# A graph network's edge layer by one-hot products per node block, with the edge terms scattered ahead of time

## What was changed

The edge layer now works per destination block like the other passes. Its edge terms (attributes times `We_edge`) are computed for all groups in the binning stage and stored to DRAM in edge order. The binning stage also computes for each edge the row of its slot (`edge_at`) and clears a slot-ordered table `attr_cells` of 98 x 128 x 26 rows. During the mean, sage1 and sage2 passes the stored terms are loaded back and GpSimd scatters them to the slot-ordered table, one indirect DMA for 128 edges. The new edge pass gathers the node terms with fp32 one-hot products of 64 columns, adds the slot-ordered edge terms, applies the ReLU, splits the result into three bf16 terms and sums them by destination with the second one-hot product. `We_out` is folded into the stacked matrix of the node product. The copies of a block's own rows move from GpSimd to VectorE, and the binning one-hots shrink from 104 to 102 columns.

The scatter plan, and the loads and scatters in `cell_pass`:

```diff
+HOT = NT + QUAD
+RANKS = 512 // HOT
+EDGE_QUADS = QUADS + 1
+EDGE_ROWS = NT * P * EDGE_QUADS
+EDGE_BATCHES = ((0, 7), (7, 13), (13, 19), (19, 25))
+SCATTER = {"mean": (0, 80), "sage1": (80, 139), "sage2": (139, NG)}
...
+            for n, g in enumerate(range(first_group, end_group)):
+                pool.wait_ge(attr_in[n % 2], (n // 2 + 1) * 16)
+                for t in range(LAST_TILES if g == NG - 1 else GROUP):
+                    at_tile = g * GROUP + t
+                    pool.indirect_dma_start(
+                        k.attr_cells[:, :],
+                        bass.IndirectOffsetOnAxis(ap=k.edge_at[:, at_tile:at_tile + 1].bitcast(I32), axis=0),
+                        attr[n % 2][:, t * D:(t + 1) * D], None).then_inc(scattered[n % 2], 16)
...
+                if not reverse and j == 0:
+                    dve.sem_inc(go)
+                    own_from = k.h if layer in ("sage2", "both") else k.x
+                    dve.tensor_copy(both_rows[:, :, 0:D], t3(column(own_from, c * CW, CW))).then_inc(summed, 1)
```

The binning stage: attribute products on TensorE, copies and stores on ScalarE, clears on the sync queue, slot rows on VectorE:

```diff
+            def attr_products(i, u):
+                for g, b, n in groups(i, u):
+                    pe.wait_ge(attr_in[b], n * 16 + 16)
+                    after(pe, attr_copied, g)
+                    pe.sem_inc(go)
+                    attr_matmuls(pe, k, ps_attr, attr[b]).then_inc(attr_mm, 1)
+
             def body(i):
                 for u in range(QUAD):
+                    attr_products(i, u)
                     rank_products(i, u)
...
+            def attr_rows(i, u):
+                for g, b, n in groups(i, u):
+                    act.wait_ge(attr_mm, g + 1)
+                    after(act, attr_out[b], n * 16)
...
+                    act.copy(done[b].rearrange("p (q h f) -> p h q f", h=2, f=D),
+                             ps_attr[:, :].rearrange("p (h q f) -> p h q f", h=2, f=D)[:, :, 0:GROUP // 2, :]
+                             ).then_inc(attr_copied, 1)
...
+                    act.dma_start(edge_rows[rows, :], done[b]).then_inc(attr_out[b], 16)
...
+            def clear(i, u):
+                s, rows = i * QUAD + u, P * EDGE_QUADS
+                part = (k.attr_cells[s * rows:(s + 1) * rows, :] if isinstance(s, int) else
+                        k.attr_cells[bass.ds(s * rows, rows), :])
+                sp.dma_start(part.rearrange("(p q) f -> p (q f)", p=P), zeros).then_inc(zeroed, 16)
...
+                dve.tensor_scalar(above, span[u][:, 0, :], block_iota[:, u, 0:1], None, ALU.is_ge
+                                  ).then_inc(mask_step, 1)
...
+                dve.scalar_tensor_tensor(member[u], span[u][:, 0, :], block_iota[:, u, HOT - 1:HOT], above,
+                                         ALU.is_le, ALU.mult).then_inc(mask_step, 1)
...
+                dve.scalar_tensor_tensor(at_value, place[b], float(EDGE_QUADS), span[u][:, 6, :], ALU.mult, ALU.add
+                                         ).then_inc(at_step, 1)
+                dve.scalar_tensor_tensor(inside, place[b], CELL - 0.5, member[u], ALU.is_le, ALU.mult
+                                         ).then_inc(at_step, 1)
+                first = dve.value_load(starts[0:1, bass.ds(s, 1)], min_val=0, max_val=TILES - SPAN)
...
+                dve.tensor_tensor(at_value, at_value, inside, ALU.mult).then_inc(at_step, 1)
...
+                dve.tensor_tensor(window, window, at_value, ALU.add).then_inc(at_added, 1)
+                dve.wait_ge(at_added, s + 2)
```

The edge pass, new (`edge_pass` is removed):

```diff
+def edge_cells(nc, k, table):
...
+        rows16 = [piece(ROW // 2).bitcast(BF16) for _ in range(2)]
+        hot = [piece(ROW) for _ in range(2)]
...
+            for d in range(NT):
+                after(sp, hot_ready, 2 * (d - 1))
+                sp.dma_start(rows16[d % 2], k.src_rows[d:d + 1, :].to_broadcast([P, ROW])).then_inc(rows_in[d % 2], 16)
+                after(sp, added, (d - 1) * n_batch)
+                sp.dma_start(attr[d % 2],
+                             k.attr_cells[d * P * EDGE_QUADS:(d + 1) * P * EDGE_QUADS, :].rearrange(
+                                 "(p q) f -> p (q f)", p=P)).then_inc(attr_in[d % 2], 16)
...
+            def remainder(n):
+                pool.wait_ge(high, n + 1)
+                after(pool, lowed, n - 2)
+                pool.tensor_tensor(t3(rest[n % 3][:, 0:width(n)]), t3(raw[n % 3][:, 0:width(n)]), term(n, 0),
+                                   ALU.subtract).then_inc(rested, 1)
+
+            def lowest(n):
+                pool.wait_ge(middle, n + 1)
+                pool.tensor_tensor(term(n, 2), t3(rest[n % 3][:, 0:width(n)]), term(n, 1), ALU.subtract
+                                   ).then_inc(lowed, 1)
...
+            def hot_half(d, half):
+                if half == 0:
+                    dve.wait_ge(rows_in[d % 2], 16 * (d // 2 + 1))
+                    after(dve, gathered, n_batch * (d - 1))
+                cols = slice(half * (ROW // 2), (half + 1) * (ROW // 2))
+                dve.tensor_scalar(hot[d % 2][:, cols], rows16[d % 2][:, cols], k.lane1[:, 0:1], None, ALU.is_equal
+                                  ).then_inc(hot_ready, 1)
...
+            def add(d, j):
...
+                dve.wait_ge(gathered, n + 1)
+                after(dve, rested, n - 2)
...
+                dve.tensor_tensor(raw[n % 3][:, 0:wide], ps_rows[n % 4][:, 0:wide],
+                                  attr[d % 2][:, lo * D:hi * D], ALU.add).then_inc(added, 1)
...
+            def rectify(n):
+                act.wait_ge(added, n + 1)
+                after(act, segmented, n - 2)
+                part = raw[n % 3][:, 0:width(n)]
+                act.activation(part, part, ACT.Relu).then_inc(rectified, 1)
+                act.wait_ge(rectified, n + 1)
+                act.copy(term(n, 0), t3(part)).then_inc(high, 1)
+
+            def middles(n):
+                act.wait_ge(rested, n + 1)
+                act.copy(term(n, 1), t3(rest[n % 3][:, 0:width(n)])).then_inc(middle, 1)
...
+            def gather(n):
+                d, j = divmod(n, n_batch)
+                lo, hi = EDGE_BATCHES[j]
+                pe.wait_ge(hot_ready, 2 * (d + 1))
+                after(pe, added, n - 3)
+                for q in range(lo, hi):
+                    at = (q - lo) * D
+                    for c in range(QUAD):
+                        cell = QUAD * q + c
+                        rows = min(cell, NT - 1)
+                        mm = pe.matmul(ps_rows[n % 4][c * CELL:(c + 1) * CELL, at:at + D],
+                                       hot[d % 2][:, cell * CELL:(cell + 1) * CELL],
+                                       k.h[:, rows * D:(rows + 1) * D], start=True, stop=True)
+                mm.then_inc(gathered, 1)
...
+                for q in range(lo, hi):
+                    mm = pe.matmul(out, pick[d % 2][:, :, 1 + SPILLS + q], parts[n % 3][:, q - lo, :],
+                                   start=False, stop=False)
...
+            for n in range(batches + 2):
+                if n < batches:
+                    gather(n)
+                if n >= 2:
+                    segment(n - 2)
```

More of the change, by code:

```diff
@@ L133, in alloc @@
     k.block_at = sb("block_at", [P, BLOCKS])
-    k.stack = {m: sb(f"stack_{m}", [P, D]) for m in ("mean", "sage1", "sage2", "both")}
+    k.stack = {m: sb(f"stack_{m}", [P, D]) for m in ("mean", "sage1", "sage2", "edge", "both")}
     k.spill_at = sb("spill_at", [P, 2 * SPILLS], I32)
+    k.spill_edge = sb("spill_edge", [P, SPILLS], I32)
     k.spill_of = sb("spill_of", [P, 2 * SPILLS])
@@ L280, in _ @@
                 dve.tensor_copy(tile[0:D, :], mat(k, spec["self"][0]))
-                dve.tensor_copy(tile[D:P, :], mat(k, spec["agg"], D))
+                if layer != "edge":
+                    dve.tensor_copy(tile[D:P, :], mat(k, spec["agg"], D))
             link(dve.tensor_tensor(dist, dst_all.rearrange("p (g t) -> p g t", t=GROUP),
@@ L332, in sort_stage @@
         go, step, pe_done, fetched = sem("s_go"), sem("s_step"), sem("s_pe_done"), sem("s_fetched")
+        attr_in = [sem(f"s_attr_in{b}") for b in range(4)]
+        attr_out = [sem(f"s_attr_out{b}") for b in range(4)]
+        attr_mm, attr_copied, zeroed, zero_ready = (
+            sem("s_attr_mm"), sem("s_attr_copied"), sem("s_zeroed"), sem("s_zero_ready"))
+        mask_step, at_step, at_added = sem("s_mask_step"), sem("s_at_step"), sem("s_at_added")
         src, dst, next_dst = (k.h[:, n * TILES:(n + 1) * TILES].bitcast(I32) for n in range(3))
         temps = [k.yw[:, n * TILES:(n + 1) * TILES] for n in range(5)]
[L336 to L339, removed]
+        fields = k.room[:, 0:7 * TILES].rearrange("p (f t) -> p f t", f=7)
+        key, low_src, low_dst, other, self_slot, edge_id, home = (fields[:, f, :] for f in range(7))
+        assert 7 * TILES <= NP + WINDOW
+        spilled = k.bench[:, SPAN * HOT // 2:SPAN * HOT // 2 + BLOCKS * SPAN]
+        attr = [k.h[:, b * GROUP * D:(b + 1) * GROUP * D] for b in range(4)]
+        done = [k.h[:, (4 + b) * GROUP * D:(5 + b) * GROUP * D] for b in range(4)]
```

(108 more changed lines are left out.)

440 lines of the change are left out of this document (246 added, 194 removed).

## The program it belongs to

```python
def _L2_gnn_ref(h, e, W1, b1, W2, b2, W3, b3, edge_index):
    src, dst = (edge_index[0], edge_index[1])
    msg_input = jnp.concatenate([h[src], e], axis=-1)
    hidden = jax.nn.relu(msg_input @ W1 + b1)
    messages = hidden @ W2 + b2
    agg = jax.ops.segment_sum(messages, dst, num_segments=h.shape[0])
    h_new = jax.nn.relu(jnp.concatenate([h, agg], axis=-1) @ W3 + b3)
    return h_new
...
edge_index = jnp.stack([src, dst])
x = _layernorm(x + _L0_gnn_ref(x, ..., src, dst), axis=-1)                 # mean
x = _layernorm(x + _L1_gnn_ref(x, edge_index, ...), axis=-1)               # sage1, sage2
x = _layernorm(x + _L2_gnn_ref(x, edge_attr_64, ..., edge_index), axis=-1) # edge
x = _layernorm(x + _L3_gnn_ref(x, src, dst, L3_gnn_W), axis=-1)            # bwd, both
return x
```

## The kernel as it stood

| | us |
|---|---|
| median of 3 runs | 7224.24 |
| lowest, highest | 7221.29, 7246.4 |
| the profiled execution | 7248.47 |
| its span in the trace | 7246.6 |

### Its profile

How to read it: one execution, slowest core, us unless ns; L and a number is a source line. 1 busy time by engine, 2 the same in 40 slices (tenths; PEclk the granted TensorE clock), 3 DMA queues, 4 the chain that set the end, 5 groups by cost and what they waited for, 6 DMA issues and landing times. The chain is left out here.

```text
span 7246.6 us, 192738 instructions
## 1 busy us (share of the span) xinstructions
PE 4953.7 (68%) x75735; PEld 3896.2 (54%) x75735; DVE 3650.9 (50%) x9138; ACT 2708.4 (37%) x3960; POOL 2978.7 (41%) x3969
## 2 busy tenths in 40 slices
PE   1444444488883999798975655555556659998888
PEld 0222222266662777577754555555555547776776
DVE  4666666666657555555542222222222246665655
ACT  0000000266653777666630000000000028886666
POOL 3999999600002000100017777777777750000000
PEclk9666666699996999899976666566665669999999
DMA  3000000133322444333322222222222224433333
GB/s 47 6 6 6 6 6 6 40 111 107 111 88 74 135 135 135 105 107 110 112 64 53 52 54 54 54 54 53 52 54 54 54 55 143 143 142 120 125 122 105
DMA packets 410021, 554.25 MB, mean 76 GB/s; under 512 B 289377, under 2 KB 292641, under 8 KB 409334
## 3 DMA queue, kind: packets, MB, share of 16 engines
q1 hardware_dynamic: 282692, 475.10, 20.4%
q0 software_dynamic: 53600, 54.86, 4.0%
q10 hardware_dynamic: 73042, 14.13, 1.0%
HBM read 520.42 MB, written 17.33 MB: 74 GB/s over the span
## 5 line engine op out<-in xcount | busy, mean ns | idle before, releaser
L1650 ACT CAST room<-c_ps_rows 128x768 bf16<-128x768 f32 (+1 forms) x3080 | 2329.6, 804 | 967.5 <-PE c_ps_rows L1678 923.1
L1008 POOL DMA_INDIRECT bench<-table_pre,idx x1661 | 1632.0, 983 | 595.0 <-issue 486.1
L1678 PE MATMUL c_ps_rows<-yw_nm,room 128*32 128x192 bf16 (+1 forms) x49000 | 1468.4, 254 | 519.0 <-DVE room L1558 419.7
L1700 PE MATMUL c_ps_sum<-room 128*128 128x192 bf16 (+1 forms) x12250 | 1487.2, 260 | 10.3 <-issue 8.4
L1678 PEld LDWEIGHTS c_ps_rows<-yw_nm,room 128*32 128x32 bf16 x49000 | 969.4, 97 | 855.9 <-issue 456.4
L1700 PEld LDWEIGHTS c_ps_sum<-room 128*128 128x128 bf16 x12250 | 1152.4, 148 | 254.8 <-issue 248.7
L906 PE MATMUL ps_attr<-mats,yw_nm 64*128 64x64 f32 x3328 | 408.3, 419 | 903.4 <-DVE yw_nm L914 894.5
L1561 DVE TENSOR_TENSOR room<-bench 128x3584 bf16<-128x3584 bf16 x490 | 993.6, 2028 | 0.0
L914 DVE TENSOR_TENSOR yw_nm<-ps_attr,bench 128x512 f32<-128x512 f32 x208 | 143.8, 692 | 1504.1 <-DMA bench<-table_pre,idx 1504.1
L906 PEld LDWEIGHTS ps_attr<-mats,yw_nm 64*128 64x128 f32 x3328 | 375.4, 321 | 967.4 <-issue 967.4
L1072 ACT ACTIVATE yw_nm<-yw_nm 128x512 f32<-128x512 f32 x208 | 131.0, 630 | 1854.1 <-DVE yw_nm L914 1854.1
(11 more groups left out here) (300 smaller groups left out, 4706.8 us busy)
## 6 DMA issues: line engine op xcount, KB each, us to landing
room<-cell_src_rows SPq DMA_DIRECT2D x392, 800.0 KB, 4.3
room<-cell_dst_rows SPq DMA_DIRECT2D x98, 800.0 KB, 4.3
yw_nm<-in_attr SPq DMA_DIRECT2D x208, 256.0 KB, 2.8
bench<-table_pre,idx POOLq DMA_INDIRECT x1661
yw_nm<-room SPq DMA_DIRECT2D x100, 60.0 KB, 2.3
idx<-in_cols SPq DMA_DIRECT2D x208, 8.0 KB
first<-in_first SPq DMA_DIRECT2D x208, 0.5 KB
table_x<-x_nm SPq DMA_DIRECT2D x14, 224.0 KB, 2.4
```

The lines of the kernel that those rows point to most:

```text
L1008: pool.indirect_dma_start(k.gath[b][:, t, 0:D], None, table[0:NP, :], bass.IndirectOffsetOnAxis(ap=k.idx[b][:, t:t + 1], axis=0)).then_inc ...
L1650: act.copy(got[m % 4][:, 0:BATCH * wide].rearrange("p (a c) -> p a c", a=2), ps_rows[m % 2][:, :].rearrange("p (a c) -> p a c", a=2)[:, :, ...
L1678: mm = pe.matmul(ps_rows[m % 2][c * CELL:(c + 1) * CELL, at:at + wide], hot[d % 2][:, cell * CELL:(cell + 1) * CELL], k.parts3[:, cell, 0: ...
L1700: mm = pe.matmul(out, pick[d % 2][:, :, 1 + SPILLS + q], got[m % 4][:, s * wide:(s + 1) * wide], start=False, stop=q == QUADS - 1)
```

## Measured

Run time went down by 2.7%.

The changed kernel takes 7031.88 us (median of 4 runs, 7022.91 to 7040.37) against 7225.57 us on the same chip: a ratio of 0.9726, interval 0.9702 to 0.975. That is 194 us less where 724 had been forecast.

What follows compares the result with a forecast made beforehand. The prediction took GpSimd's indirect gathers to set the old edge stage and TensorE the new one. Sum: 7224 - 965 (edge stage) + 180 (scattering passes) + 60 (binning) = 6500 us; range 6150 to 6930 us.

Steps and rivals of the forecast that it cites:

- What the scatters cost beside the earlier passes: Mean, sage1 and sage2 passes: 1661 scatters run beside them, adding 180 us for all three, own-row copies included.
- the price of 1.27 us a scatter: Scattering passes: at 1.27 us each, mean needs 813 us where it lasts 737; the others, 600 of 650 and 697 of 830.
- The possible slowing of the descriptors: Mean, sage1 and sage2 passes: VectorE, 57% busy with large bf16 operations, may slow descriptors; covered within the 180 us.
- 45 ns for an fp32 gather record: New edge pass: estimate between 30 and 123 ns; 200 records take 9 us of TensorE's 12 us block step.
- Binning: Binning stage: TensorE takes the attribute products, 4 us a block; with the eight-group tail and longer VectorE chain, +60 us.
- The strongest way to slower: New edge pass: fp32 gathers not side by side, 123 ns a record, stage 2700 us, end 8020 us; slower 0.10.

## Afterwards

### Why the prediction was wrong in size

The direction was right: the kernel is faster, because the edge stage no longer waits for one indirect gather after another (2192 us before, 1463 after). The gain was 194 us where 724 had been forecast, because two terms of the sum were mis-sized, by about the same amount; a third was nearly right:

- **What the scatters cost beside the earlier passes** (mean, sage1 and sage2, where GpSimd writes the edge terms to their slots, 1661 indirect DMAs) was put at 180 us with the copies of a block's own rows. It measured 428: +210, +116 and +102 us; the last two passes, for which nothing had been put down, took 15 us more. With the scatters alone left out the kernel took 6626 us instead of 7032, so the scatters cost 406 us. With every second one left out it took 6643: it is not the single scatter that costs, but that GpSimd's back-to-back issue needs longer than the pass (333 scatters at 1.18 us and 0.32 us of issue each fill all of a 500 us stretch of the mean pass), and the sync engine's queue, which also issues each block's row loads, waits for them 632 of 700 us. The step that failed is the price of 1.27 us a scatter, taken from the gathers of the old edge stage, where VectorE was 27% busy. At that price sage1 (472 scatters in 666 us) and sage2 (549 in 809) were said to have room; at the measured 1.55 us they need 732 and 851 us and have none. The possible slowing of the descriptors was seen, but priced as a small allowance and not as a rate to be held against each pass.
- **Why a scatter costs 1232 ns and not 970**: GpSimd's scatter is held up while VectorE runs its large one-hot comparisons. With the comparison of two SBUF tensors left out of these passes the mean scatter fell to 1060 ns, the mean pass by 85 us and the kernel by 246 us, part of which is VectorE's own saved work. The remaining 90 ns lie at least partly with the comparison with a scalar: in that run scatters that overlapped it alone took about 1.40 us. Of the scatters that begin inside either comparison most end 0.84 us after it (291 of 294 in the changed kernel for the one with two tensors, 152 of 192 in that run for the one with a scalar), as if they waited for its end. The Trainium skill, page "SBUF — State Buffer", section "Who interferes with whom", says that VectorE in its two-port modes locks GpSimd out of the port pair that they share; the 1.40 us agree. It has a two-tensor operation hold up a GpSimd instruction only where that one reads SBUF, and infers that descriptor generation is not delayed by it; here, scatters that overlapped such an operation alone took 1.83 us, so for an indirect DMA, whose row indices lie in SBUF, the measurement decides against that inference. That reading the indices is what waits was not tested.
- **The new edge pass** was put at 12 us a block, with TensorE as its limit and 45 ns for an fp32 gather record. The record costs 24 ns: four 32-column products do run side by side in fp32. No engine had noticeably more to do than forecast (busy per block: TensorE 9.3 us for 12, GpSimd 8.4 for 8.5, VectorE 8.4 for 9, ScalarE 6.2 for 6), and yet a block took 14.4 us, and the stage fell by 729 us instead of 965. What sets it is no engine but a loop of waits: TensorE's order puts the sum of a batch right after the gather of the next but one. That sum waits for GpSimd's second subtraction, which stands behind the first subtraction of the next batch and so behind that batch's gather, addition, ReLU and copy; that gather in turn stands behind the sum of two batches earlier. So two of a block's four batches take 7.2 us. With the sum issued three gathers behind, and nothing else changed, the edge stage fell from 1463 to 1240 us and the kernel from 7032 to 6806 us. The failed step is that a stage of four engines in sequence was priced by its busiest engine. That the loosened pass takes 12.1 us, close to the forecast 12, is chance: there GpSimd is 77% busy and TensorE 71%, and ScalarE waits for buffers.
- **Binning** was put at +60 us and measured +77. In the trace the load moves from GpSimd (busy 547 to 435 of 660 us) to VectorE (403 to 536), and GpSimd waits 251 us for VectorE; that this sets the stage was not tested.
- **The strongest way to slower**, fp32 gathers one after another at 123 ns a record, did not happen.

In sum: 729 us gained in the edge stage, 428 given back in the three passes that carry the scatters, 77 in binning and 15 in the last passes, which is the 208 us between the two profiles. The gain comes from the edge stage, which lost its chain of indirect gathers. The main cause of its being small is GpSimd's scatter stream: without it the same kernel gains 600 us, with it 194. The edge pass's loop of waits is the second: without its tightest form the kernel gains 225 us more.

### What to carry to other kernels

Work moved "behind" other stages is free only while its engine's rate, measured with those stages' own operations beside it, fits into each of them; below that it cost 17 us here, above it the whole stage takes its pace. A queue that issues both the hidden work's loads and the stage's own loads spreads a late helper's delay over every block; no run gave the two a queue each, and as a pass also ends only with its last scatter, that alone need not have helped. A pipeline of short steps over several engines is to be priced by walking one batch around its loop of waits and dividing by the number of batches that it spans; one more batch of distance was worth 223 us here, and then the number of buffers began to bind.

### What the runs showed of the hardware

- In the changed kernel an undisturbed indirect scatter of 128 rows of 256 bytes takes 0.97 us of GpSimd plus 0.30 us to the next; beside VectorE's comparison of two bf16 SBUF tensors (2.02 us) it averaged 1.83 us. Scatters that began inside that comparison ended 0.84 us after its end, 291 times of 294; one took 2.35 us. Inside a comparison with a scalar (1.05 us) it was the same 0.84 us, 152 times of 192.
- An fp32 product of 32 output columns and 64 moving columns leaves two records of 24 ns busy time each with four column groups side by side (at a granted clock of about 0.75), against 30 ns for a bf16 record of 192 moving columns.
- With every second scatter left out the mean stretch moved 154 GB/s and the mean pass with batch norm took 884 us, against 137 GB/s and 881 us with none. The row loads landed more slowly beside the scatters (median 5.8 against 4.5 us), and the pass did not lose by it.
